# Block transposes on VectorE with a DMA in place of TensorE transposes, and a new order of the work around them

**Profile.** One profiled execution on the slowest core, in us unless ns is written; L12 is line 12 of the kernel. 1 busy time (PEld: TensorE's weight loads), 2 busy tenths in 40 slices (PEclk: granted clock), 3 DMA queues, 4 the chain that ended last, 5 costly groups with the idle time before them and its releaser, 6 DMA issues.

```text
span 189.1 us, 2847 instructions
## 1 busy us (share of the span) xinstructions
PE 176.1 (93%) x951; PEld 138.6 (73%) x951; DVE 138.0 (73%) x339; ACT 90.7 (48%) x172; POOL 79.4 (42%) x106
## 2 busy tenths in 40 slices
PE   6897999989998799998999999999999999989990
PEld 6873757867757578776888788788878887757870
DVE  1929758799989857797946678569476474987964
ACT  3356135954067979030856594213665602555110
POOL 3545200279143990008769910017694000342650
PEclk9999999999999999999999999999999999999998
DMA  4999997920033000050023300001140000001404
GB/s 170 364 389 387 388 309 171 359 43 14 0 80 143 3 2 0 2 168 3 0 111 122 100 3 0 0 0 57 58 142 25 3 0 3 0 0 55 160 36 192
DMA packets 12221, 19.21 MB, mean 102 GB/s; under 512 B 2812, under 2 KB 3328, under 8 KB 12208
## 3 DMA queue, kind: packets, MB, share of 16 engines
q1 hardware_dynamic: 12208, 19.05, 29.3%
HBM read 14.83 MB, written 4.21 MB: 101 GB/s over the span
## 4 chain that ended last, share of the span: by engine, by line
PE 59%; DVE 11%; issue 2%; ACT 1%; POOL 1%; DVEq 0%; POOLq 0%
PE bank L352 38%; PE bank L476 3%; PE bank L503 2%; PE bank L432 2%; PE bank L461 2%; PE bank L527 1%; PE bank L529 1%; DVE h2lo L1104 1%; PE bank L579 1%; DVE stats L969 1%; PE bank L455 1%; PE bank L458 1%; DVE xs L1158 1%; DVE stats L1165 1%; PE bank L366 1%
## 5 line engine op out<-in xcount | busy, mean ns | idle before, releaser
L1410 POOL TENSOR_TENSOR rstd<-var_eps,neg_half 128x1 f32<-128x1 f32 x16 | 8.8, 550 | 47.2 <-DVE var_eps L1169 47.2
L352 PE MATMUL bank<-wup_lo,h2hi 128*128 128x512 f32 x64 | 26.6, 416 | 0.0
L832 ACT ACTIVATE xn_p<-xs,shift,rstd 128x512 f32<-128x512 f32 x16 | 12.9, 814 | 27.5 <-POOL shift L1413 27.5
L352 PE MATMUL bank<-wup_hi,h2hi 128*128 128x512 f32 x64 | 25.2, 395 | 0.0
L352 PE MATMUL bank<-wup_hi,h2lo 128*128 128x512 f32 x64 | 25.2, 394 | 0.0
L352 PE MATMUL bank<-h1lo,wqkv_hi 128*128 128x512 f32 x48 | 19.8, 413 | 1.2 <-ACT wqkv_hi L825 1.2
L1425 POOL TENSOR_TENSOR xs<-xs,f_gb 128x512 f32<-128x512 f32 x14 | 17.9, 1290 | 7.2 <-DVE f_gb L1223 7.2
L1402 POOL TENSOR_TENSOR xs<-xs,gabo 128x512 f32<-128x512 f32 x16 | 20.3, 1295 | 0.1
L352 PE MATMUL bank<-h1hi,wqkv_hi 128*128 128x512 f32 x48 | 19.0, 396 | 0.0
L352 PE MATMUL bank<-h1hi,wqkv_lo 128*128 128x512 f32 x48 | 18.9, 394 | 0.0
L1387 POOL TENSOR_TENSOR wo_ga<-wo_raw,ga_bc 128x512 f32<-128x512 f32 x4 | 5.1, 1281 | 29.3 <-DMA ga_bc<-gates_dram 14.9
(11 more groups left out here) (178 smaller groups left out, 420.0 us busy)
## 6 DMA issues: line engine op xcount, KB each, us to landing
out_dram<-xs SPq DMA_DIRECT2D x16, 256.0 KB, 2.0
stage<-in_L_wmod_dram SPq DMA_DIRECT2D x3, 1024.0 KB, 7.6
xs<-in_L_wmod_dram SPq DMA_DIRECT2D x3, 1024.0 KB, 9.7
xs<-in_L_attn_x_dram SPq DMA_DIRECT2D x3, 1024.0 KB, 6.8
xs<-in_L_attn_x_dram SPq DMA_DIRECT2D x2, 512.0 KB, 3.8
f_gb<-in_L_ffn_W_up_dram SPq DMA_DIRECT2D x1, 1024.0 KB, 10.2
gb_bc<-gates_dram SPq DMA_DIRECT2D x4, 256.0 KB, 3.6
xn_p<-in_L_attn_Wqkv_dram SPq DMA_DIRECT2D x4, 192.0 KB, 8.6
```

Source lines behind the costliest of these rows:

```text
L352: mm = nc.tensor.matmul(dst, w, m, start=first and i == 0, stop=last and i == total - 1)
L832: nc.scalar.activation(xn2_p[:, t, :], xs[:, b, t, :], ACT.Identity, bias=shift[:, 1, t:t + 1], scale=rstd[:, 1, t:t + 1]).then_inc(S["xn2 ...
L1410: nc.gpsimd.tensor_tensor(rstd[:, 1, t:t + 1], var_eps[:, 1, t:t + 1], neg_half[:, 0:1], ALU.pow).then_inc(S["ln2_rstd"], 1)
```

**Starting point.**

| | before |
|---|---|
| median of 3 runs | 190.87 us (190.68 to 191.09) |
| the profiled execution's own time | 191.06 us |
| its span | 189.1 us |
| TensorE busy | 176.1 us (93%), granted clock 0.997 |
| VectorE busy | 138.0 us (73%) |
| ScalarE busy | 90.7 us (48%) |
| GpSimd busy | 79.4 us (42%) |
| TensorE busy from 90 to 160 us of the span | 10.00 of each 10 us |

**Computes.**

```python
mod = (_silu(L0_c) @ L0_wmod).reshape(L0_c.shape[0], 6, 1, -1)
sa, ca, ga, sb, cb, gb = (mod[:, 0], mod[:, 1], mod[:, 2], mod[:, 3], mod[:, 4], mod[:, 5])
ga = (2 * (ga >= 0) - 1) * jnp.maximum(jnp.abs(ga), 0.25)
gb = (2 * (gb >= 0) - 1) * jnp.maximum(jnp.abs(gb), 0.25)
h = _layernorm(x, axis=-1) * (1 + ca) + sa
x = x + ga * _L0_attn_ref(h, Wqkv, bqkv, Wo, bo)
h = _layernorm(x, axis=-1) * (1 + cb) + sb
x = x + gb * _L0_ffn_ref(h, W_up, gate_w, expert_bias, lora_A, lora_B)
...
# attention: softmax(q k^T / sqrt(128)) v, then Wo; scores are 512 x 512 per batch
# feed-forward: h @ W_up.T, plus lora_B[e] @ (lora_A[e] @ h), e = argmax(gate_w @ h + bias)
```

**Modification.** Batches 2 and 3 have no x1 transposes on TensorE. ScalarE writes their xn1 in an order of blocks, VectorE turns the 32x32 blocks in place (four instructions), and sixteen DMAs of 64 KB from SBUF to SBUF bring the blocks to their partitions; h1's two parts are then read from SBUF, with tokens in an order of blocks. Queries are put back in token order where q is evacuated (its low part in four instructions), keys and values stay in blocks. h1's parts come later in the order of ScalarE and VectorE: on VectorE behind o's low part and ahead of the residuals. The x2 transposes of a batch stand behind the whole qkv of the next one, and scores follow; q's and k's parts are made ahead of h2's. GpSimd makes the three copies of lora_b that VectorE made. In the first stage VectorE evacuates the modulation's first rows with 1/4 added to each, so that the columns need one operation; and in the last batch the fourth residual goes ahead of h2's first low part.

```diff
+TURNED = 2
+BLOCK = 32
+NB = P // BLOCK
...
+        xn1_blocks = xn1[:].rearrange("p t h -> p (t h)").rearrange("p (a k t i) -> p a k t i", a=NB, k=NK, t=NT)
+        turned_x1 = stage[:].rearrange("p t h -> p (t h)").rearrange("p (c k e) -> p c k e", c=NB, k=NK)
...
+            def move_turned(b):
+                sp.wait_ge(S["xn1_turned"], NT * (b - TURNED + 1))
+                if b > TURNED:
+                    sp.wait_ge(S["h1_lo"], NK * b)
+                for a in range(NB):
+                    for c in range(NB):
+                        sp.dma_start(turned_x1[a * BLOCK:(a + 1) * BLOCK, c].rearrange("p k e -> p (k e)"),
+                                     xn1_blocks[c * BLOCK:(c + 1) * BLOCK, a].rearrange("p k t i -> p (k t i)")
+                                     ).then_inc(turned_moved, 16)
...
@@ TensorE, first stage
-            for t in range(NT - 1):
-                first_x1_transposes((t,))
-                keep_warm(bank[4], 2)
+            first_x1_transposes((0,))
+            keep_warm(bank[4], 2)
             modulation(0)
-            first_x1_transposes((NT - 1,))
+            first_x1_transposes((1,))
+            keep_warm(bank[5], 1)
+            first_x1_transposes((2,))
             first_modulation_columns(0)
             first_modulation_columns(1)
-            keep_warm(bank[5], 4)
+            first_x1_transposes((3,))
+            keep_warm(bank[5], 3)
...
@@ TensorE
+            qkv(1, (3,))
             x2_transposes(0)
-            qkv(1, (3,))
...
             for b in range(1, B):
                 last = b == LAST
-                if b > 1:
-                    scores(b)
-                    v_transposes(b)
-                if last:
-                    up(b - 1, 0)
-                else:
-                    up(b - 1, 0, (0, 1))
-                    x1_transposes(b + 1)
-                    up(b - 1, 0, (2, 3))
+                scores(b)
+                v_transposes(b)
+                if b == 1:
+                    gate_shift_columns()
+                gate_and_lora_a(b - 1)
+                up(b - 1, 0)
                 z_to_tokens(b - 1)
+                up(b - 1, 1, (0,))
                 p_transposes(b)
-                up(b - 1, 1)
+                up(b - 1, 1, (1, 2, 3))
...
                 if not last:
-                    qkv(b + 1, (0, 1))
+                    qkv(b + 1, range(NK))
                     x2_transposes(b)
-                    qkv(b + 1, (2, 3))
-                    gate_and_lora_a(b)
...
@@ VectorE
+            def turn_blocks(b):
+                for t in range(NT):
+                    xn1_done(dve, b, t + 1)
+                    nc.vector.transpose(xn1_blocks[:, :, :, t], xn1_blocks[:, :, :, t]).then_inc(S["xn1_turned"], 1)
...
-            for a in range(3):
-                nc.vector.tensor_copy(lora_b_rep[:, :, a, :], lora_b_raw[:]).then_inc(S["loraB_rep_ready"], 1)
             o_low(0)
...
+            qk_low(1)
             h2_low(0)
-            qk_low(1)
             for b in range(1, B):
                 last = b == LAST
                 maxima(b)
+                if b == 1:
+                    turn_blocks(2)
                 v_low(b)
                 if b == 1:
                     gate_shift()
-                if not last:
-                    h1_low(b + 1)
+                    ln1_stats(3, (0, 1, 2, 3))
+                    ln1_moments(3)
...
                 choose_expert(b - 1)
                 inverse_sums(b)
-                if b + 2 < B:
-                    ln1_stats(b + 2, (0, 1, 2, 3))
-                    ln1_moments(b + 2)
                 o_low(b)
...
                 if not last:
+                    h1_low(b + 1)
                     for t in range(NT):
                         residual(b, t)
                         ln2_moments(b, t)
                         if t != 1:
                             gate_ffn(b - 1, (0, 0, 1, 2)[t])
                     gate_ffn(b - 1, 3)
+                    if b == 1:
+                        turn_blocks(3)
+                    qk_low(b + 1)
                     h2_low(b)
-                    qk_low(b + 1)
                 else:
-                    for t in range(3):
+                    for t in range(NT):
                         residual(b, t)
                         ln2_moments(b, t)
                         if t == 1:
                             gate_ffn(b - 1, 0)
                     last_h2_low(0)
-                    residual(b, 3)
-                    ln2_moments(b, 3)
...
@@ GpSimd
             ln1_deviation(1)
+            for a in range(3):
+                nc.gpsimd.tensor_copy(lora_b_rep[:, :, a, :], lora_b_raw[:]).then_inc(S["loraB_rep_ready"], 1)
             output_weights(0)
```

More of the change, by code:

```diff
@@ L64, in psum_plan @@
         if b == 1:
+            order += [(7, "gzb")]
+        order += [(f[2], "gz", b - 1)]
+        if b == 1:
             order += [(f[2], "gate_row", "gb")]
         order += [(f[0], "F", b - 1, 0)]
-        if not last:
-            order += [(m[kt], "x1T", b + 1, kt) for kt in range(NK)]
         order += [(m[4], "zl", b - 1)] + [(m[t], "PT", b, t) for t in range(NT)] + [(f[1], "F", b - 1, 1)]
@@ L76, in psum_plan @@
             order += [(m[i], "qkv", b + 1, j) for j, i in enumerate((4, 1, 2))]
-            order += [(m[3], "x2T", b, 0), (m[0], "x2T", b, 1), (f[1], "x2T", b, 2), (f[2], "x2T", b, 3), (f[0], "gz", b)]
-            m, f = (m[3], m[0], m[4], m[1], m[2]), (f[1], f[2], f[0])
-        else:
-            order += [(m[4], "x2T", b, 0), (m[1], "x2T", b, 1), (m[4], "x2T", b, 2), (m[2], "F", b, 0),
-                      (m[1], "x2T", b, 3), (m[0], "gz", b, 0), (m[3], "F", b, 1), (m[4], "zl", b, 0), (m[0], "gz", b, 1),
-                      (f[0], "zl", b, 1), (f[1], "F", b, 2), (m[1], "zT", b, 0), (f[2], "F", b, 3), (m[0], "zT", b, 1)]
+            order += [(m[3], "x2T", b, 0), (m[0], "x2T", b, 1), (f[1], "x2T", b, 2), (f[2], "x2T", b, 3)]
+            m, f = (f[0], m[4], m[1], m[2], m[3]), (m[0], f[1], f[2])
+        else:
+            order += [(m[4], "x2T", b, 0), (m[1], "x2T", b, 1), (m[3], "x2T", b, 2), (m[2], "F", b, 0),
+                      (m[0], "x2T", b, 3), (m[1], "gz", b, 0), (m[4], "F", b, 1), (m[3], "zl", b, 0), (m[1], "gz", b, 1),
+                      (f[0], "zl", b, 1), (f[1], "F", b, 2), (m[0], "zT", b, 0), (f[2], "F", b, 3), (m[1], "zT", b, 1)]
     place, earlier, holds = {}, {}, [None] * 8
@@ L158, in adaln_block @@
         o_lo = sb("o_lo", [P, T], F32R)
-        gz = sb("gz", [2 * GZ, T])
+        gz_home = sb("gz", [P, T])
+        gz = gz_home[0:2 * GZ, :]
         z_sum = sb("z_sum", [P, NT, GZ])
@@ L165, in adaln_block @@
         f_gb = sb("f_gb", [P, 4, H])
-        lora_b_rep = xn1[:, 0, 0:NK * ZROWS].rearrange("p (k a z) -> p k a z", k=NK, a=3)
-        fb_hi = stage[:, 0, :]
+        lora_b_rep = gz_home[:, 0:NK * ZROWS].rearrange("p (k a z) -> p k a z", k=NK, a=3)
+        fb_hi = c_rows
+        xn1_blocks = xn1[:].rearrange("p t h -> p (t h)").rearrange("p (a k t i) -> p a k t i", a=NB, k=NK, t=NT)
+        turned_x1 = stage[:].rearrange("p t h -> p (t h)").rearrange("p (c k e) -> p c k e", c=NB, k=NK)
         mod_rows = gb_bc
@@ L190, in adaln_block @@
         gates_out = sem("gates_out")
+        turned_moved = sem("turned_moved")
         stored = sem("stored")
@@ L240, in tiles_of, with moved, by_blocks, by_tokens @@
             return range(2 * half[0], 2 * half[0] + 2) if half else range(NT)
+        def moved(engine, b):
+            engine.wait_ge(turned_moved, 16 * NB * NB * (b - TURNED + 1))
+        def by_blocks(columns):
+            return columns.rearrange("p (c e) -> p c e", c=NB)
+        def by_tokens(columns):
+            return columns.rearrange("p (t c i) -> p c t i", c=NB, t=NT)
         def xn1_done(engine, b, t=NT):
@@ L317, in _ @@
             sp.dma_start(xs[:, 3], x_v[3]).then_inc(x_in[3], 16)
+            move_turned(2)
             write_gate(1)
@@ L744, in h1_high @@
                 for kt in kts:
+                    if b and kt == 0:
+                        act.wait_ge(S["qkv_psum"], 3 * b)
+                    if b >= TURNED:
+                        moved(act, b)
+                        nc.scalar.activation(by_blocks(h1hi[:, kt, :]), turned_x1[:, :, kt], ACT.Copy,
+                                             scale=modT["ca"][:, kt, b:b + 1]).then_inc(S["h1_hi"], 1)
+                        continue
                     act.wait_ge(S["x1T_psum"], NK * b + kt + 1)
@@ L757, in modulation_rows @@
                 nc.scalar.activation(mod_rows[:, g % 2, :], at("mod", g)[:], ACT.Copy).then_inc(S["mod_rows_ready"], 1)
[L759 to L763, removed]
             def qkv_evacuate(b):
@@ L771, in qkv_evacuate @@
                         act.wait_ge(S["qb_ready"], 1)
-                    nc.scalar.activation(qk_hi[:, j, :], at("qkv", b, j)[:], ACT.Identity,
-                                         bias=qb[:, j, b:b + 1]).then_inc(S["qk_hi_ready"], 1)
```

(63 more changed lines are left out.)

49 lines of the change are left out of this document (18 added, 31 removed), and 2 rows, old and new, of the table order.

**Effect.** Change in run time: -3.5%.

| | before | after |
|---|---|---|
| ratio of the executions at an undisturbed clock | 1 | 0.9646 (95% interval 0.9606 to 0.9685) |
| that ratio times 190.87 us | 190.87 us | 184.1 us |
| the profiled execution's own time, its span | 191.06 us, 189.1 us | 184.51 us, 182.8 us |
| TensorE busy, granted clock | 176.1 us, 0.997 | 170.1 us, 1.000 |
| VectorE busy | 138.0 us | 139.8 us |

The changed kernel is faster, by 6.8 us of 190.87.

A forecast was written before the change was run, and what follows sets the result against it. TensorE was taken to bound from about 86 to 159 us, VectorE's order before, the last batch's normalisation near the end. 3.9 + 1.75 + 1.0 + 0.6 - 1.9 - 1.3 = 4.05 us off 190.87 gave 186.8 us, range 183.8 to 189.6.

The forecast's parts named there:

- The transposes: 1.75 us for each of two batches: On TensorE, x1 transposes of batches 2 and 3 go away, 1.75 us each; the first is included in the projection's 3.9.
- A block transpose costs a plain pass: On VectorE, four block transposes take about 2.8 us, at 0.7 us a tile, in place of h1's low parts, 2.73 us.
- q and k ahead of h2's parts: scores of batch 1 about 2.6 us sooner: Batch 1's scores stood behind h2's low parts, 2.63 us; with q and k first they start about that much sooner.
- The output projection of batch 1 only 3.9 us sooner, and 0.6 us for the first stage: VectorE, full up to batch 1's output projection, limits its gain to some 3.9 us; the first stage gives an estimated 0.6.
- the copies: The lora_b copies held VectorE 3.75 us just ahead of o's low part; perhaps 0.9 us of that reaches TensorE.
- h1's low parts ahead of the residuals stall TensorE by 1.9 and 1.3 us: At up's fourth tile, TensorE waits for the first gate product's bank: 1.9 us in batch 1, 1.3 in batch 2.
- The end: 1.0 us: In the last batch, the fourth residual moved forward takes about 1.0 us of the last wait of 1.4 us.
- The DMAs have some 10 us and cost nothing: The DMAs have some 10 us before their data is wanted, so they cost nothing.
- The way to slower: Block transposes take twice a plain pass, or DMAs delay the gates; VectorE sets batches 1 and 2: 192 us; slower 0.08.

**Why the prediction was right, and where it missed.**

The prediction was 186.8 us with a range of 183.8 to 189.6, and faster with a chance of 0.88; the changed kernel takes 184.1 us. Direction and range hold, the gain was 6.8 us where 4.05 were summed.

The main cause of the outcome: about a third of the gain is the turning, and two thirds come from the new order of the work around it, most of it ahead of batch 1's scores, which start 4.69 us sooner (58.14 in place of 62.83 us). With the x1 transposes of batches 2 and 3 back on TensorE, h1's parts again ahead of those of the probabilities, batch 3's first statistics in their old place behind the choice of the expert, and the rest of the change kept, the kernel took 0.9777 of the time before, so the turning gives 2.5 us (1.2 to 3.8 by the ends of the intervals). With the lora_b copies back on VectorE it took 0.9725, so their move gives 1.5 us; with the first stage as before 0.9700, so that gives 1.0 us; with h2's parts again ahead of q's and k's in batch 0 0.9689, 0.8 us, which the intervals do not tell from nothing. In the last batch the wait of 1.4 us for the last normalised tile is gone, with one of 0.4 us for h2's high part in its place, and the gain grows by 1.1 us from the last output projection (158.06 to 152.84 us of the span) to the end (189.1 to 182.8). That these add up to 6.9 us of 6.8 proves little: each part was undone by itself, each difference has an interval of 2 us or more, and the last term was read from the traces and not tried. The traces divide the 6.3 us of the span in this way: 4.69 us ahead of batch 1's scores, where there is no turning yet; 2.1 us by the turning behind them (124.7 us to the end, 126.8 with the transposes back); and 0.5 us lost there to the rest of the new order, with the 1.1 us of the end counted in (126.8 us against 126.3 in the kernel before).

Step by step:

- **The transposes: 1.75 us for each of two batches.** For batch 3 nearly right: from up's fourth tile of batch 0 to the output projection of batch 2 the gain grew from 4.67 to 6.07 us, by 1.4 us. For batch 2 the time came back as a wait of 2.3 us for gz, the product that chooses the expert, whose bias stands behind the block transposes on VectorE. That wait is not what the turning cost: VectorE was full up to the probabilities' low parts, done at 73.69 us, and TensorE came to the product that reads them at 73.98, so 0.3 us at most could be won there. A kernel with the bias ahead of the block transposes does not settle it: it was 3.9 us slower, because the bias waited out GpSimd's additions (3.74 us in place of 0.72) and TensorE's clock fell in a wait of 4.3 us. The block transposes pay in batch 1 because their input is early: their 2.48 us stand where VectorE otherwise idles (in the kernel with the transposes back on TensorE 2.33 us for v's high part from ScalarE and 1.39 us for h1's, whose input comes from those transposes).
- **A block transpose costs a plain pass.** Right: 2.48 us for four, estimated 2.8. The Trainium skill, on the page VectorE: DVE Perf Modes, section "The three transpose paths", says that VectorE transposes 32x32 blocks only; that agrees with the sixteen DMAs that this kernel needs to bring the blocks to their partitions.
- **q and k ahead of h2's parts: scores of batch 1 about 2.6 us sooner.** Not borne out as a gain: with only this put back between batches 0 and 1, they started 0.55 us later, their first product that reads a low part 1.8 us later, and the kernel took 0.8 us more, which the intervals do not tell from nothing.
- **The output projection of batch 1 only 3.9 us sooner, and 0.6 us for the first stage.** Mis-sized: 5.34 us sooner, where these two terms give 4.5. The first stage gave 1.0 us and the copies 1.5 us, where 0.6 and 0.9 were taken. The reason given, that VectorE is full up to this projection, holds only up to the probabilities' low parts; from there TensorE works up to the projection without a wait, and VectorE is ready 2.2 us early.
- **h1's low parts ahead of the residuals stall TensorE by 1.9 and 1.3 us.** This is the step that missed most. The stalls are there and in that place, at 0.67 and 0.48 us (the gain falls from 5.34 to 4.67 and from 6.07 to 5.59 us at up's fourth tile; TensorE waits 0.9 us in all for the gate product). The gate product's bank is empty 5.3 us after h1's low parts begin (80.71 to 86.05 us), and TensorE wants it 5.1 us after the projection begins; stalls of 1.9 and 1.3 us would need h1's low parts to begin some 1.7 and 1.1 us behind the projection. They began 0.22 us behind it in batch 1 (80.71 and 80.49 us) and 0.09 us in batch 2 (116.85 and 116.76). VectorE had o's low part done at 78.3 us, 2.2 us ahead of the projection: the projection is behind TensorE's own work now, not behind VectorE. Another 0.37 us is lost between up's fourth tile of batch 1 and the last output projection (5.59 to 5.22 us), for which the sum had no term; no run shows its cause.
- **The end: 1.0 us.** Right, 1.1.
- **The DMAs have some 10 us and cost nothing.** They cost nothing, but by luck more than by this working: from the first issue to the last landing they take 12.1 us (10.1 us of issues and 2.0 us to land). They were in time because h1's high part starts 13.6 us after the first issue (79.97 and 66.39 us), with 1.5 us to spare.
- **The way to slower** did not come: the block transposes are as fast as a plain pass, and TensorE is busy in 71.4 of the 72.4 us between the output projections of batches 1 and 3.

**What to carry to other kernels.**

Work whose inputs are ready early can cost less than its length says, since it can fill an engine's idle time, as the 2.48 us of block transposes did here; the same work tied to the bottleneck's progress can't. When a part is undone in an experiment, look at what else in the order leaned on it: here taking the block transposes away said 5.4 us, 2.9 of which were the place of a neighbour, batch 3's first statistics. A tiny VectorE operation beside a train of GpSimd passes can have the price of the rest of the train (3.74 us for 72x4 values), so move it by GpSimd's timeline too and not only by its own length.

**What the runs showed of the hardware.**

- **VectorE behind GpSimd.** A copy of 128x128 on VectorE, SBUF to SBUF, took 1.24 us while GpSimd ran additions of 1.27 us; on GpSimd it took 0.26 us. A tensor_scalar on 72x4 values, begun 1.3 us into four GpSimd additions, took 3.74 us and ended with the fourth of them (67.26 and 67.24 us); in the changed kernel its 0.72 us ended with the fourth too (67.83 and 67.81 us), and behind such additions, in the kernel with h2's parts made ahead of q's and k's, it took 0.23 us. The Trainium skill, on the page SBUF — State Buffer, section "Who interferes with whom", says that copy and tensor_scalar can take ports that VectorE shares with GpSimd, and that the second to come is held off until the first is done. The copies agree with it; the 3.74 us lasted over several GpSimd instructions in a row, which is longer than that sentence says. Low parts read from PSUM (0.68 us each) kept their pace beside the same additions, and so did the block transposes, SBUF to SBUF (2.48 us for four, all inside GpSimd's additions from 62.77 to 67.81 us). With h1's parts now read from SBUF they can be hit: in the profiled execution with the copies put back, GpSimd's next products fell on them, the four took 4.83 us in place of 2.74, and TensorE waited 2.7 us behind them in place of 0.6.
- **A pause of TensorE can cost twice.** In the kernel with gz's bias moved ahead of the block transposes, TensorE stood still for 4.3 us, and the granted clock fell from 1.00 to 0.50, that is from 2.4 to 1.2 GHz, for 6.8 us; sixteen transposes took 3.32 us in place of 1.91. A wait of 1.0 us for q's low part, in the kernel with h2's parts made ahead of q's and k's, was followed by a fall to 0.50 in the profiled execution; its mean clock was 0.991 there and in one more, and 1.000 in the two others. The wait of 2.3 us for gz was followed by 1.00 in the changed kernel and by 0.55 (mean of 2 us) in the profiled execution with the copies put back, so the length of one wait does not tell whether the clock falls. The Trainium skill, on the page TensorE: Matmul & The Clock Gate, section "Part 1: The HAM clock gate", says that an idle TensorE is put back to half its clock. The pause of 4.3 us agrees with it; that the same wait of 2.3 us once had the fall and once not is what these traces add.
- **DMA issue.** A DMA of 64 KB within SBUF took 0.63 us to issue, so sixteen held SyncE's queue for 10.1 us, and the gate rows, ready at 74.9 us, went out at 76.54 us behind them.
